# Attention context from float32 numerators and values instead of split halves

## The diff under test

The numerators go into TensorE as whole float32 weights, and the values as whole float32 columns (`v_full`, with the ones): one matmul for each block in place of three. `num_lo`, `v_hi` and `v_lo` are no longer made: GpSimd loses two subtractions a slot, VectorE one a pair (and the eight of the last pair). The subtraction that makes `ctx_l` goes from VectorE to GpSimd. The context waits for the exponentials themselves.

```diff
             def run(p, u, batch, slots=range(4)):      # GpSimd
-                def lo(s):
-                    for h in range(2):
-                        pool.wait_ge(exp_done, 8 * p + 2 * s + h + 1)
...
-                        last = pool.tensor_tensor(num_lo[:, u % 2, s, h, :], num[:, u % 2, s, h, :],
-                                                  num_hi[:, u % 2, s, h, :, 1], ALU.subtract)
-                    last.then_inc(lo_pool, 1)
...
+                    if s == 2 and valid(p, -2):
+                        pool.wait_ge(ctx_hi, p - 2 + 1)
+                        pool.tensor_tensor(ctx_l, ctxn[:, u % 2, :, :].rearrange("p t c -> p (t c)"),
+                                           ctx_h, ALU.subtract).then_inc(ctx_lo, 1)
...
-                            nc.scalar.activation(v_hi[:, u % 2, :, :, 0:K],
+                            nc.scalar.activation(v_full[:, u % 2, :, :, 0:K],
...
-                            nc.vector.tensor_tensor(ctx_l, ctxn[:, u % 2, :, :].rearrange("p t c -> p (t c)"),
-                                                    ctx_h, ALU.subtract).then_inc(ctx_lo, 1)
...
-                            nc.vector.tensor_tensor(v_lo[:, u % 2, :, :, :],
-                                                    ps_proj.rearrange("p (t h c) -> p t h c", t=QT, h=2),
-                                                    v_hi[:, u % 2, :, :, 0:K], ALU.subtract).then_inc(v_lo_done, 1)
...
                     for k in range(QT):                # TensorE, context(s)
                         if s == 0:
-                            if p == PAIRS:
-                                pe.wait_ge(lo_dve, 2 * k + 2)
-                            else:
-                                pe.wait_ge(lo_pool, 4 * (p - 1) + k + 1)
+                            pe.wait_ge(exp_done, 8 * (p - 1) + 2 * k + 2)
                         for q in (q0, q0 + 1):
                             qs = slice(q * P, (q + 1) * P)
-                            c = ps_ctx[:, q * P:q * P + K + 1]
-                            mm(c, num_hi[:, o, k, h, qs, 1], v_hi[:, o, k, h, :], k == 0 and q == 0, False)
-                            mm(c[:, 0:K], num_hi[:, o, k, h, qs, 1], v_lo[:, o, k, h, :], False, False)
-                            last = mm(c, num_lo[:, o, k, h, qs], v_hi[:, o, k, h, :], False, k == QT - 1)
+                            last = mm(ps_ctx[:, q * P:q * P + K + 1], num[:, o, k, h, qs], v_full[:, o, k, h, :],
+                                      k == 0 and q == 0, k == QT - 1)
```

More of the change, by code:

```diff
@@ L81 @@
 ACT_TAIL = {3: ((65, 2),)}
-DVE_TAIL = {0: ((64, 1),), 1: ((64, 2),), 2: ((64, 3),), 3: ((65, 0),), 4: ((65, 2),), 7: ((66, 0),), 10: ((67, 0),)}
+POOL_TAIL = {3: ((65, 2),)}
+DVE_TAIL = {0: ((64, 1),), 1: ((64, 2),), 2: ((64, 3),), 3: ((65, 0),), 7: ((66, 0),), 10: ((67, 0),)}
 def layer(nc, x, Wq, bq, Wk, bk, Wv, bv, Wo, bo, gamma, beta, router_w, e_bias,
@@ L128, in layer @@
         flat = f16(take(2 * 4 * S // 2)).rearrange("p (r k q) -> p r k q", r=2, k=4)
-        v_hi = f16(take(2 * QT * 2 * (K + 1) // 2)).rearrange("p (r t h c) -> p r t h c", r=2, t=QT, h=2)
-        v_lo = f16(take(2 * QT * 2 * K // 2)).rearrange("p (r t h c) -> p r t h c", r=2, t=QT, h=2)
+        v_at = top[0]
+        take(2 * QT * 2 * (K + 1) // 2 + 2 * QT * 2 * K // 2)
         num_at = top[0]
@@ L133, in layer @@
         num = num_flat.rearrange("p (r t h q) -> p r t h q", r=2, t=QT, h=2)
-        num_hi = num_flat.bitcast(BF16).rearrange("p (r t h q w) -> p r t h q w", r=2, t=QT, h=2, w=2)
         numlo_at = top[0]
-        num_lo = f16(take(2 * QT * 2 * S // 2)).rearrange("p (r t h q) -> p r t h q", r=2, t=QT, h=2)
+        take(2 * QT * 2 * S // 2)
+        v_full = take(2 * QT * 2 * (K + 1), numlo_at + NT * 6).rearrange("p (r t h c) -> p r t h c", r=2, t=QT, h=2)
         ctxn = take(2 * QT * P).rearrange("p (r t c) -> p r t c", r=2, t=QT)
@@ L233, in layer @@
         v_proj = sem("v_proj")
-        v_hi_done = sem("v_hi_done")
-        v_lo_done = sem("v_lo_done")
+        v_done = sem("v_done")
         stacked = [sem("stacked0"), sem("stacked1")]
@@ L244, in layer @@
         exp_done = sem("exp_done")
-        lo_pool = sem("lo_pool")
         ctx_ps = sem("ctx_ps")
@@ L274, in layer @@
         route_step = sem("route_step")
-        lo_dve = sem("lo_dve")
         coef_out = sem("coef_out")
@@ L507, in _ @@
             pool.memset(row_scale, ROW_SCALE).then_inc(pool_const, 1)
-            pool.memset(v_hi[:, :, :, :, K:K + 1], 1.0).then_inc(pool_const, 1)
+            pool.memset(v_full[:, :, :, :, K:K + 1], 1.0).then_inc(pool_const, 1)
             pool.memset(half_pow, -0.5).then_inc(pool_const, 1)
@@ L561, in route, with run @@
                                        beta_b.unsqueeze(1).broadcast_to([P, QT, D]), ALU.add).then_inc(xbeta, 1)
-            def run(p, u, batch):
-                def lo(s):
-                    for h in range(2):
-                        pool.wait_ge(exp_done, 8 * p + 2 * s + h + 1)
-                        if s == 0 and h == 0:
-                            wait(pool, ctx_ps, 2 * (p - 2) + 2)
-                        last = pool.tensor_tensor(num_lo[:, u % 2, s, h, :], num[:, u % 2, s, h, :],
-                                                  num_hi[:, u % 2, s, h, :, 1], ALU.subtract)
-                    last.then_inc(lo_pool, 1)
+            def run(p, u, batch, slots=range(4)):
                 def split_weights():
@@ L588, in split_weights @@
                                            ALU.subtract).then_inc(w_split, 1)
-                for s in range(4):
-                    if valid(p) and not (isinstance(p, int) and p == PAIRS - 1):
-                        lo(s)
+                for s in slots:
+                    if s == 2 and valid(p, -2):
+                        pool.wait_ge(ctx_hi, p - 2 + 1)
+                        pool.tensor_tensor(ctx_l, ctxn[:, u % 2, :, :].rearrange("p t c -> p (t c)"),
+                                           ctx_h, ALU.subtract).then_inc(ctx_lo, 1)
                     if isinstance(p, int) and (p, s) == (ROUTE_0, 1):
@@ L596, in run @@
                         route(0, 0, k)
-                if not isinstance(p, int) or -2 <= p - u % 2 < PAIRS:
+                if slots == range(4) and (not isinstance(p, int) or -2 <= p - u % 2 < PAIRS):
                     split_weights()
@@ L615, in run_block @@
                             route(n + 1, 1 - r, part)
+                    if isinstance(n, int) and n == 0:
+                        tail(run, POOL_TAIL.get(k, ()))
                     tile(n * TILES + k, (r * TILES + k) % 6)
+            tail(run, ((PAIRS, 2),))
             tile(0, 0)
@@ L763, in run @@
                             wait(act, ctx_ps, 2 * (p - 2) + 2)
-                            nc.scalar.activation(v_hi[:, u % 2, :, :, 0:K],
+                            nc.scalar.activation(v_full[:, u % 2, :, :, 0:K],
                                                  ps_proj.rearrange("p (t h c) -> p t h c", t=QT, h=2),
-                                                 ACT.Copy).then_inc(v_hi_done, 1)
+                                                 ACT.Copy).then_inc(v_done, 1)
                         exponential(7)
@@ L1101, in run @@
                         row_max(p + 2, u + 2, 1)
-                        if valid(p, -2):
-                            dve.wait_ge(ctx_hi, p - 2 + 1)
-                            nc.vector.tensor_tensor(ctx_l, ctxn[:, u % 2, :, :].rearrange("p t c -> p (t c)"),
-                                                    ctx_h, ALU.subtract).then_inc(ctx_lo, 1)
                     if s == 3:
                         normalise(1)
-                        if valid(p):
-                            dve.wait_ge(v_hi_done, p + 1)
-                            nc.vector.tensor_tensor(v_lo[:, u % 2, :, :, :],
-                                                    ps_proj.rearrange("p (t h c) -> p t h c", t=QT, h=2),
-                                                    v_hi[:, u % 2, :, :, 0:K], ALU.subtract).then_inc(v_lo_done, 1)
                     if isinstance(p, int) and p < FIRST:
                         rest_of_a(p, s)
[L1115 to L1121, removed]
                     for k, part in block_0_at(DVE_0, p, s):
@@ L1318, in project @@
                     if which == 0:
-                        wait(pe, v_lo_done, p)
+                        wait(pe, v_done, p)
                         if not valid(p, -1):
@@ L1335, in context @@
                     if s == 0:
-                        pe.wait_ge(v_lo_done, p)
+                        pe.wait_ge(v_done, p)
                     if p == 1 and s == 0:
@@ L1455, in _ @@
                 if k == 2:
-                    pe.wait_ge(v_lo_done, PAIRS)
+                    pe.wait_ge(v_done, PAIRS)
                 gate_up(0, 0, k)
```

## The program it belongs to

```python
scores = jnp.einsum('bqhk,bshk->bhqs', q, k) * scale
attn = jax.nn.softmax(scores, axis=-1)
ctx = jnp.einsum('bhqs,bshk->bqhk', attn, v)
attn_out = jnp.einsum('bqhk,hkd->bqd', ctx, Wo) + bo
```

## The kernel as it stood

| | |
|---|---|
| time, median of 3 | 1254.15 us |
| span of the profiled execution | 1253.1 us |
| PE busy | 1220.3 us (97%), 12473 matmuls |
| DVE busy | 1065.1 us (85%) |
| ACT busy | 885.5 us (71%) |
| POOL busy | 992.1 us (79%) |

### Profiler output for the unedited kernel

How to read it: one execution, slowest core, us unless ns; L and a number is a source line. 1 busy time by engine, 2 the same in 40 slices (tenths; PEclk the granted TensorE clock), 3 DMA queues, 4 the chain that set the end, 5 groups by cost and what they waited for, 6 DMA issues and landing times. The chain is left out here.

```text
span 1253.1 us, 33481 instructions
## 1 busy us (share of the span) xinstructions
PE 1220.3 (97%) x12473; PEld 684.5 (55%) x12473; DVE 1065.1 (85%) x1967; ACT 885.5 (71%) x1586; POOL 992.1 (79%) x1218
## 2 busy tenths in 40 slices
PE   3999999999999999999999999999999999999998
PEld 0466666666666666666666644444444444444443
DVE  6789888888888998989999788787888878787875
ACT  4788877777777778787777666666667676667554
POOL 2788888888888999988888586868786877777665
PEclk7899999999999999999999999999999999999999
DMA  7455565665654655654565254444444444444442
GB/s 185 103 105 110 99 116 106 111 110 113 107 113 107 123 109 116 109 115 109 110 114 109 69 145 127 142 140 140 139 144 134 142 136 141 137 131 136 139 143 85
DMA packets 186863, 152.60 MB, mean 122 GB/s; under 512 B 104721, under 2 KB 143953, under 8 KB 186705
## 3 DMA queue, kind: packets, MB, share of 16 engines
q1 hardware_dynamic: 186704, 150.50, 50.6%
HBM read 80.16 MB, written 3.15 MB: 66 GB/s over the span
## 5 line engine op out<-in xcount | busy, mean ns | idle before, releaser
L1179 PE MATMUL bank<-arena 128*128 128x65 f16 (+2 forms) x12344 | 1210.0, 263 | 19.8 <-DVE arena L1059 7.1
L1179 PEld LDWEIGHTS bank<-arena 128*128 128x128 f16 (+1 forms) x12344 | 669.7, 98 | 547.5 <-issue 88.2
L570 POOL TENSOR_TENSOR arena<-arena 128x512 f16<-128x512 f32 x504 | 538.1, 1094 | 81.7 <-ACT arena L723 81.4
L608 POOL TENSOR_TENSOR arena<-arena 128x256 f16<-128x256 f32 x528 | 342.4, 676 | 131.8 <-ACT arena L784 126.8
L723 ACT ACTIVATE arena<-bank 128x512 f32<-128x512 f32 x512 | 291.7, 595 | 120.8 <-PE bank L1179 104.0
L1050 DVE TENSOR_REDUCE arena<-bank 128x2 f32<-128x1024 f32 x256 | 311.5, 1218 | 43.3 <-PE bank L1179 43.2
L784 ACT ACTIVATE arena<-arena 128x512 f16<-128x512 f32 x264 | 164.7, 624 | 96.8 <-DVE arena L1144 95.2
L1144 DVE TENSOR_TENSOR arena<-arena,bank 128x512 f32<-128x512 f32 x264 | 181.6, 688 | 59.1 <-ACT bank L779 36.2
L1136 DVE TENSOR_TENSOR arena<-arena,bank 128x512 f32<-128x512 f32 x256 | 173.8, 679 | 26.8 <-PE bank L1179 24.1
L779 ACT ACTIVATE bank<-bank 128x512 f32<-128x512 f32 x264 | 153.3, 581 | 56.7 <-PE bank L1179 56.2
L1059 DVE SCALAR_TENSOR_TENSOR arena<-bank,arena 128x512 f16<-128x512 f32 x128 | 95.3, 744 | 18.9 <-ACT arena L713 18.7
(11 more groups left out here) (106 smaller groups left out, 369.2 us busy)
## 6 DMA issues: line engine op xcount, KB each, us to landing
arena<-coef_rows SPq DMA_DIRECT2D x512, 128.0 KB, 2.9
arena<-arena SPq DMA_DIRECT2D x256, 128.0 KB, 2.4
arena<-arena SPq DMA_DIRECT2D x64, 256.0 KB, 3.1
arena<-in_L_attn_x SPq DMA_DIRECT2D x9, 256.0 KB, 3.5
arena<-in_L_ffn_Wg SPq DMA_DIRECT2D x32, 64.0 KB, 2.3
arena<-in_L_ffn_Wu SPq DMA_DIRECT2D x32, 64.0 KB, 2.2
arena<-in_L_ffn_Wd SPq DMA_DIRECT2D x32, 64.0 KB, 2.2
arena<-arena SPq DMA_TRANSPOSE x128, 3.4
```

Source lines behind the costliest of these rows:

```text
L570: last = pool.tensor_tensor(num_lo[:, u % 2, s, h, :], num[:, u % 2, s, h, :], num_hi[:, u % 2, s, h, :, 1], ALU.subtract)
L608: last = pool.tensor_tensor(hid_lo[:, r, at], hid[:, r, at], hid_hi[:, r, at], ALU.subtract)
L1179: return nc.tensor.matmul(out_, lhsT, rhs, start=start, stop=stop, skip_group_check=True)
```

## A guess before measuring

TensorE was taken to bound the kernel, busy 99.81 of 100 us in attention. 64 float32 passes a pair would cost 3.5 to 4.0 us more, 220 to 255 us over 64 pairs, giving 1486 us, range 1435 to 1525.

## On the chip

The edit cost 20.6% of the run time.

The kernel after takes 1513.26 us (median of 4, 1512.75 to 1513.88) against 1254.47 us before: 20.6% slower, ratio 1.2062 with a 95% interval of 1.2045 to 1.2079, or 258.8 us. Spread over the 64 pairs of heads that is 4.04 us a pair.

The account below looks back on a forecast made before the run.

Parts of the forecast that it names:

- a float32 pass is held by its weights: Context matmuls on TensorE: float32 weight loads, not the 55 ns stream of 65 columns, hold each pass to 107 to 115 ns.
- The upper end: Float32 context pass on TensorE: at most 115 ns, from 16 bias passes in 2.0 us with the last one's 277 ns set apart.
- The lower end: Float32 context pass on TensorE: 107 ns, from a float32 load of about 108 ns, taking a half-precision load as about 15 ns.
- the half-precision context takes 3.4 us a pair: Old context on TensorE: 96 matmuls at 36 ns, from 30 loads started within 1.07 us, about 3.4 of a pair's 10.5 us.
- The new context, put at 6.9 to 7.4 us: New context on TensorE: 64 float32 passes a pair, 6.9 to 7.4 us, 3.5 to 4.0 us more than before.
- what VectorE and GpSimd lose or take over is off the path: Subtractions removed or moved on VectorE and GpSimd: both have slack (90.56 and 91.33 us busy in 100), so next to nothing returns.
- The way to the other side: Context on TensorE: a 141 ns load hides behind the 55 ns stream, time stays about 1252 us; within 0.2% had chance 0.03.

## Review

### Why the prediction was right, and where a term was off

The forecast was 1486 us, between 1435 and 1525; the kernel took 1513.26 us.

- The main cause. The context's 96 half-precision matmuls a pair of heads started 30 ns apart, 2.9 us in all; the 32 float32 ones run as 64 passes, each with a weight load of its own, that start 112 ns apart but for two in a pair, 7.0 us a pair. TensorE had no idle time to take this up (99.81 us busy in 100 us of attention before, 100.00 after), so some 4 us a pair times 64 pairs went into the time: 258.8 us. With 96 half-precision matmuls of the old shapes put back (the low parts left out of the sum), and all other parts of the change kept, the kernel took 1251.74 us.
- That a float32 pass is held by its weights, at 107 to 115 ns, and not by its stream of 55 ns: right. With 128 columns streamed in place of 65 the passes stayed 112 ns apart; with 64 columns of weights in place of 128 they fell to 58 ns, which the stream of 65 columns alone may need. The Trainium skill, "TensorE: Matmul & The Clock Gate", section "LDWEIGHTS", says that a load takes its columns divided by 1.2, in ns, which makes 107 ns for 128 columns (an estimate by that page of the Trainium skill); this case's 112 ns agree, with 5 ns on top. The Trainium skill, the same page, section "Weight-path perf modes — Fast Weight Load (FWL) and DoubleRow", has a faster load for 128 columns of weights that are not float32. The trace fits that: here 128 columns in half precision let matmuls start 30 ns apart, though no run shows that mode by itself.
- How the 107 to 115 ns were reached was in part luck. The upper end came from the eight float32 matmuls of the bias in the trace before, two records each, whose passes start 112 ns apart. They stream 128 columns, and float32 transposes that stream as many start 109 ns apart, so those rows alone could not tell the load from the stream. The lower end rests on 15 ns for a half-precision load, and no run shows that term: the loads' records take 98 ns and their starts lie 30 ns apart.
- That the half-precision context takes 3.4 us a pair, 36 ns a matmul: this term was mis-sized; it is 30 ns and 2.9 us. The stretch of 30 loads in 1.07 us that it came from held 24 context matmuls, but also four of 128 columns ahead of them, which start some 56 ns apart, two loads for the matmuls behind, and the whole length of the last load. Dividing the stretch by all its loads spread their time over the context's. The half microsecond a pair that the old context was made too dear is 32 us over 64 pairs. The new context, put at 6.9 to 7.4 us, took 7.0, and TensorE idled 4 us less than before; so the forecast was 27 us too low.
- That what VectorE and GpSimd lose or take over is off the path: right within 3 us. GpSimd lost 463 us of work, and with the half-precision matmuls kept this and all else of the change moved the time from 1254.78 to 1251.74 us. With the context's low part alone back on VectorE the kernel took 1513.81 us, no change.
- The way to the other side, a load as cheap as that of the float32 transposes (141 ns a record) that hides behind the stream, did not come about: a transpose is one record a call, and its load is shorter than the 191 or 192 ns of a float32 matmul's pass. Float32 is not one load record; the row must be one of the same operation. That way was also put at too low a time, 1252 us: 64 passes at 55 ns take 3.5 us a pair, and against the 2.9 us measured for the old context that is some 38 us more, not the same time (an estimate from these numbers). By this, float32 would have lost here even with its loads hidden.

### What to carry to other kernels

Count a matmul by the larger of its stream and its weight load. Here three half-precision matmuls of 64 or 65 columns at 30 ns (90 ns) beat one float32 matmul of two passes at 112 ns (224 ns), though it is a third of the instructions; with few columns streamed, float32 weights are the price, and the stream could nearly double, from 65 to 128 columns, for 0.9% of the time. When TensorE is busy without a gap, work taken from other engines buys next to nothing: 463 us off GpSimd gave 3 us. And a pace is best read by counting starts in two nested windows inside one kind of work, not by dividing a mixed stretch.

### What the runs showed of the hardware that was not expected

- A matmul can be recorded as started while its weights are still coming in, and the wait is then inside its record: 65 float32 columns took 275 ns where the matmul started 57 ns after its load, whose record is 192 ns long, but 220 ns where the load had begun 217 ns ahead, while a matmul of 512 columns ran; with 64 columns of weights they took 222 ns. The profile models the ends of matmuls, so the pace is the firmer sign: 112 ns from pass to pass, but 56 to 59 ns behind a first pass whose weights were early. The Trainium skill, "TensorE: Matmul & The Clock Gate", section "Architectural detail: the array is 16× 32×32, not 1× 128×128", says that a matmul can begin before its weight load is complete; the 57 ns agree. So "busy PE" here held some 55 ns of waiting in nearly every pass, and no idle time showed it.
- The tail of a float32 load reaches into the next half-precision one: that load took 153 ns in place of 98, and its matmul started 111 ns after the last pass.
- Changing the width of the weights between neighbouring matmuls was not hidden. Going from 128 float32 columns to 64 took 205 ns from one matmul to the next and 107 ns to the one behind it; going from 64 float32 columns to 128 half-precision ones, which changes the type as well, took 155 ns, against 111 ns from 128 float32 columns. The pace within 64 columns was 58 ns. This took back some 75 us of the 180 us that the smaller loads would have saved.
